# Rows of x gathered ahead into a ring of 12 blocks; x copied in pieces of 3.2 KB; spline factors formed in layer 0

## The edit

The index `inI` gets a semaphore, and POOL gathers blocks 0 to 9 already in `setup`, while the other engines prepare; the ring `gx0` of 12 blocks lies in `HDW`, which nothing uses before `place`. `layer0` gathers block n + 10 and adds block n - 2 in step n. ScalarE issues the copy of x once the indices have landed, ahead of that of `attr16` and not after the shifted tables; x goes in 4000 pieces of 3.2 KB (before 160 of 80 KB), `attr16` in 1000 pieces (before 100). The 16 operations that form `basis` move from `setup` to blocks 8, 16, 24 and 32 of `layer0`; in `setup` the small operations on sigma and mu come ahead of the last tables.

```diff
-XP = 160
+XP = 4000
+XRING, AHEAD = 12, 10
...
+def fetch_x(e, g, i):
+
+    r = i % XRING
+    for q in range(Q):
+        e.indirect_dma_start(g["gx0"][:, r, q, :], None, g["a"]["x"], index_column(g["inI"], i, q)).then_inc(g["gotx"][r], 16)
+
+
+def factors3(g):
+
+    HS = g["HS"]
+    return (HS[:, 0:3 * ROWS].rearrange("p (d r) -> p d r", d=3),
+            HS[:, 3 * ROWS:9 * ROWS].rearrange("p (w d r) -> p w d r", w=2, d=3))
...
@@ setup, ScalarE (ACT) @@
-            e.wait_ge(s["shift"], 32)
-            e.dma_start(g["attr16"][0:E, :].rearrange("(p n) f -> p (n f)", p=100), a["attr16"].rearrange("(p n) f -> p (n f)", p=100)).then_inc(s["attr"], 16)
+            e.wait_ge(s["idx"], 16 * 10)
             e.dma_start(g["table"][0:N, :].rearrange("(p n) f -> p (n f)", p=XP), a["x"].rearrange("(p n) f -> p (n f)", p=XP)).then_inc(g["copied"], 16)
+            e.dma_start(g["attr16"][0:E, :].rearrange("(p n) f -> p (n f)", p=1000), a["attr16"].rearrange("(p n) f -> p (n f)", p=1000)).then_inc(s["attr"], 16)
             e.wait_ge(s["vec"], 16 * len(early))
...
@@ setup, GpSimd (POOL) @@
             e.memset(zero[:, :], 0.0).then_inc(s["zero"], 1)
+            e.wait_ge(s["in"], 1)
+            for i in range(AHEAD):
+                fetch_x(e, g, i)
...
@@ setup, VectorE (DVE) @@
-            e.tensor_scalar(g["inI"][:, :], g["dstE"][:, :], float(N - 1), None, ALU.min)
+            e.tensor_scalar(g["inI"][:, :], g["dstE"][:, :], float(N - 1), None, ALU.min).then_inc(s["in"], 1)
...
-            e.wait_ge(s["p3"], 2)
-            for k in range(KS):
-                after(e, s["bk"], k)
-                e.tensor_scalar(bt[:, 0], p3, float(KS - 1), float(-k), ALU.min, ALU.add).then_inc(s["base"], 1)
-                e.wait_ge(s["base"], 3 * k + 1)
-                e.scalar_tensor_tensor(bt[:, 1], bt[:, 0], -1.0, bt[:, 0], ALU.mult, ALU.max).then_inc(s["base"], 1)
-                e.wait_ge(s["base"], 3 * k + 2)
-                e.tensor_scalar(bt[:, 0], bt[:, 1], -1.0, 1.0, ALU.mult, ALU.add).then_inc(s["base"], 1)
-                e.wait_ge(s["base"], 3 * k + 3)
-                e.tensor_scalar(g["basis"][:, :, :, k], bt[:, 0], 0.0, None, ALU.max).then_inc(s["bk"], 1)
-
...
@@ layer0 @@
-        gx = sb(c, "gx", [P, 2, Q, F])
+        gx = g["gx0"]
...
-            lag = 4
-
-            def fetch(i, k):
-
-                after(e, s["xt"], i - 1)
-                for q in range(Q):
-                    e.indirect_dma_start(gx[:, k, q, :], None, a["x"], index_column(g["inI"], i, q)).then_inc(s[f"got{k}"], 16)
+            lag = XRING - AHEAD
+
+            def fetch(i):
+
+                after(e, s["xt"], i - XRING + 1)
+                fetch_x(e, g, i)
...
                 if n >= lag:
                     add(n - lag, n % 2)
-                if n < BLOCKS:
-                    fetch(n, n % 2)
+                if n + AHEAD < BLOCKS:
+                    fetch(n + AHEAD)
...
             def enter(i, k, j):
-                after(e, s[f"got{k}"], 64 * j)
+                e.wait_ge(g["gotx"][i % XRING], 64 * (i // XRING + 1))
                 after(e, s["xe"], i)
-                e.transpose(xd[:, :], gx[:, k, :, :], ident).then_inc(s["xt"], 1)
+                e.transpose(xd[:, :], gx[:, i % XRING, :, :], ident).then_inc(s["xt"], 1)
...
+            p3, bt = factors3(g)
+
+            def factors(i, k, j):
+                n = i // 8 - 1
+                if i % 8 or not 0 <= n < KS:
+                    return
+                after(e, s["bk"], n)
+                e.tensor_scalar(bt[:, 0], p3, float(KS - 1), float(-n), ALU.min, ALU.add).then_inc(s["base"], 1)
+                e.wait_ge(s["base"], 3 * n + 1)
+                e.scalar_tensor_tensor(bt[:, 1], bt[:, 0], -1.0, bt[:, 0], ALU.mult, ALU.max).then_inc(s["base"], 1)
+                e.wait_ge(s["base"], 3 * n + 2)
+                e.tensor_scalar(bt[:, 0], bt[:, 1], -1.0, 1.0, ALU.mult, ALU.add).then_inc(s["base"], 1)
+                e.wait_ge(s["base"], 3 * n + 3)
+                e.tensor_scalar(g["basis"][:, :, :, n], bt[:, 0], 0.0, None, ALU.max).then_inc(s["bk"], 1)
...
-            staged(e, (4, picks), (1, exponent), (3, sums), (2, split), (2, shared), (2, last_part), (1, messages), (3, firsts))
+            staged(e, (4, picks), (1, exponent), (3, sums), (2, split), (2, shared), (2, last_part), (1, messages), (3, firsts), (3, factors))
...
@@ build @@
+        g["gx0"] = g["HDW"][:, 8:8 + XRING // 2].rearrange("p b w c -> p (b w c)").rearrange("p (r q f) -> p r q f", r=XRING, q=Q)
+        g["gotx"] = [nc.alloc_semaphore(f"x_got{r}") for r in range(XRING)]
```

More of the change, by code:

```diff
@@ L300, in setup @@
                               "wT wTc wc wcc sg cc cd raw prow row z zz pcol col cnt tt shift diff part ns prv rr rawb prowb rowb "
-                              "pcj colj pcb colb bwd trb trbc rev")
+                              "pcj colj pcb colb in bwd trb trbc rev")
         zero = sb(c, "zero", [P, P])
@@ L320, in setup @@
         nsE, bE = sb(c, "nsE", [P, ROWS]), sb(c, "bE", [P, ROWS])
-        p3 = HS[:, 0:3 * ROWS].rearrange("p (d r) -> p d r", d=3)
-        bt = HS[:, 3 * ROWS:9 * ROWS].rearrange("p (w d r) -> p w d r", w=2, d=3)
+        p3, _ = factors3(g)
         pt, pw = psum(c, "pt", [P, 2, P]), psum(c, "pw", [P, 2, P])
@@ L598, in _ @@
             e.scalar_tensor_tensor(mu, mu, -1.0, sg, ALU.mult, ALU.mult)
+            e.wait_ge(s["p3t"], 1)
+            for h, p in ((0, pd), (1, pd2)):
+                e.tensor_scalar(p3[:, :, h * HR:(h + 1) * HR], p[:, :, 0:HR], float(KS - 1), 0.0, ALU.mult, ALU.max).then_inc(s["p3"], 1)
+            e.wait_ge(s["rev"], 1)
+            byhalf = g["cntD"][:, :].rearrange("p (h r) -> p h r", h=2)
+            e.tensor_scalar(byhalf, pt[:, :, 0:HR], -1.0, None, ALU.add).then_inc(s["cnt"], 1)
+            e.wait_ge(s["cnt"], 3)
+            e.tensor_tensor(byhalf, byhalf, prv[:, :, 0:HR], ALU.add)
+            e.wait_ge(s["wT"], 1)
+            e.tensor_copy(w1bT[:, :], pw[0:DH, 0, 0:DH]).then_inc(s["wTc"], 1)
+            e.wait_ge(s["wc"], 1)
+            e.tensor_copy(wc, pw[0:DH, 1, 0:DI]).then_inc(s["wcc"], 1)
+            e.wait_ge(s["wc"], 2)
+            e.tensor_copy(bcv, pw[0:DI, 0, 0:1]).then_inc(s["wcc"], 1)
 def layer0(nc, g):
@@ L605, in layer0 @@
     with ExitStack() as c:
-        s = sems(c, nc, "l0", "const bsame blast perm vec wcd same g hit cp pk " + GATHER + " sent row0 row1 att0 att1 " + ln_sems("e")
+        s = sems(c, nc, "l0", "const bsame blast perm vec wcd same g hit cp pk base bk sent row0 row1 att0 att1 " + ln_sems("e")
                  + " xt gau g2 g3 ex m mw hi r1 mid lo sc eq cb ld0 ld ld2 ld3 addi sum av pad")
```

## The program it belongs to

```python
N, F, D, O, E = (100000, 32, 3, 32, 25000)
h = jnp.maximum(_layernorm(x, axis=-1), 0.0)
row, col = src, dst
diff = edge_attr_3[:, None, :] - mu[None, :, :]
gaussian = jnp.exp(jnp.sum(-0.5 * diff ** 2 / (1e-14 + sigma[None] ** 2), axis=-1))
msg = h[col] * gaussian
x = x + (segment_sum(msg, row, N) @ W.T + b)       # layer 0
...
# layer 1, three spline convolutions, uses factors of the edge attributes
v = edge_attr_3 * (KS - 1)                          # KS = 4
basis, wi = products of the distances of v to the knots 0..3
```

## The kernel as it stood

| what | value |
|---|---|
| measured time, median of 3 runs | 4580.8 us (4571.4 to 4586.96) |
| profiled execution: its time, its span | 4598.97 us, 4597.2 us |
| busy in the whole span | DVE 72%, PE 62%, POOL 58%, ACT 32% |
| gathers of layer 0 (L668), 200 | 211.5 us busy, 1058 ns each |
| adds of layer 0 (L676), 200 | 329.7 us busy, 1649 ns each |
| copy of x (12500 KB), issue to landing | 47.8 us, issued at 27.55 us |
| 45 to 70 us: DMA engines' share, rate | 1.01, 337 GB/s |
| 200 to 500 us: busy per 100 us, POOL / DVE / PE | 82 / 65 / 60 us |
| 740 to 750 us: busy of DVE in 10 us | 8.75 us |

### Profiler output for the unedited kernel

The page is one execution under the profiler, slowest core; times in us unless marked ns, Lnnn a source line. Parts: engine busy times, 40 slices in busy tenths (PEclk is TensorE's granted clock), DMA queues, the critical chain, the costliest instruction groups (busy, mean ns, idle before and its releaser), DMA issues. The chain is left out here.

```text
span 4597.2 us, 45855 instructions
## 1 busy us (share of the span) xinstructions
PE 2839.4 (62%) x11009; PEld 1586.8 (35%) x11009; DVE 3293.5 (72%) x7249; ACT 1467.6 (32%) x3159; POOL 2658.9 (58%) x2658
## 2 busy tenths in 40 slices
PE   2665654545567774777647776556477667668753
PEld 1444443222223233333333333333233232256643
DVE  3666664676679988899888888656488688767521
ACT  1555543333322222333223332223143343323221
POOL 1888886777721116555465655756455354477476
PEclk9955555777689998999889999656588788889877
DMA  6333332343322211444314442499664474389300
GB/s 186 50 47 48 49 46 37 99 108 101 97 74 67 67 54 37 66 64 66 52 36 68 71 66 54 41 62 64 66 79 78 58 74 79 53 36 37 18 11 10
DMA packets 371099, 284.81 MB, mean 62 GB/s; under 512 B 127330, under 2 KB 369924, under 8 KB 370151
## 3 DMA queue, kind: packets, MB, share of 16 engines
q0 software_dynamic: 92896, 35.52, 23.9%
q1 hardware_dynamic: 275678, 229.23, 17.2%
q10 hardware_dynamic: 2264, 17.12, 1.1%
HBM read 165.54 MB, written 132.81 MB: 65 GB/s over the span
## 5 line engine op out<-in xcount | busy, mean ns | idle before, releaser
L201 POOL DMA_INDIRECT gx<-runs,ptrI x800 | 757.7, 947 | 504.5 <-issue 218.4
L1123 PE MATMUL py<-Wl,TT 128*128 128x512 f32 x1200 | 631.2, 630 | 30.0 <-DVE prod L1213 30.0
L1070 POOL TENSOR_TENSOR zv<-zv,yz 128x500 f32<-128x500 f32 x150 | 186.5, 1244 | 620.9 <-DVE zv L1200 498.3
L188 POOL DMA_INDIRECT gx<-runs,ptrI x400 | 382.2, 955 | 141.0 <-issue 94.3
L1213 DVE TENSOR_TENSOR prod<-py,cf 128x512 f32<-128x512 f32 x600 | 409.0, 682 | 25.1 <-PE py L1123 22.2
L1222 DVE TENSOR_REDUCE msg<-prod 128x32 f32<-128x512 f32 x600 | 407.8, 680 | 20.6
L676 POOL DMA_INDIRECT table<-av,ai x200 | 329.7, 1649 | 96.0 <-issue 60.0
L173 DVE RECIPROCAL sd<-sd 128x256 f32<-128x256 f32 (+1 forms) x150 | 222.3, 1482 | 183.1 <-ACT sd L110 182.7
L1123 PEld LDWEIGHTS py<-Wl,TT 128*128 128x128 f32 x1200 | 209.0, 203 | 241.0 <-ACT TT L1157 95.2
L668 POOL DMA_INDIRECT gx<-in_x,inI x200 | 211.5, 1058 | 127.0 <-issue 118.3
L722 PE MATMUL ps<-MSG,G 100*128 100x257 bf16 (+2 forms) x1200 | 228.1, 378 | 63.2 <-ACT found L768 63.2
(11 more groups left out here) (389 smaller groups left out, 7490.1 us busy)
## 6 DMA issues: line engine op xcount, KB each, us to landing
yz<-yf SPq DMA_DIRECT2D x150, 250.0 KB, 2.9
yf<-zv SPq DMA_DIRECT2D x150, 250.0 KB, 2.4
runs<-ag SPq DMA_DIRECT2D x300, 64.0 KB, 1.6
gx<-runs,ptrI POOLq DMA_INDIRECT x1200, 4.7
row<-srcflat SPq DMA_DIRECT2D x200, 64.0 KB
xi<-xsd SPq DMA_DIRECT2D x100, 128.0 KB, 10.5
table<-in_x ACTq DMA_DIRECT2D x1, 12500.0 KB, 47.8
tb<-table SPq DMA_DIRECT2D x50, 250.0 KB
```

The lines of the kernel that those rows point to most:

```text
L188: e.indirect_dma_start(dst[:, k, q, :], None, src, index_column(table, i, q)).then_inc(s[f"got{k}"], 16)
L201: e.indirect_dma_start(dst[:, r, q, :], None, src, index_column(table, i, q)).then_inc(s[f"got{r}"], 16)
L1070: e.tensor_tensor(zv[:, k], zv[:, k], yz[:, k], ALU.add).then_inc(s["zy"], 1)
L1123: e.matmul(py[bank[q]][:, :], TT[:, k, q, :], Wl[:, :, :], start=True, stop=True).then_inc(s["y"], 1)
```

## Measured

The kernel now needs 0.56% less time.

The changed kernel took 4556.46 us (median of 9 runs, 4544.6 to 4566.56) against 4580.8 us before (9 runs, 4571.4 to 4589.38): a ratio of 0.9944, 95% interval 0.9933 to 0.9954, so 21 to 31 us less. The two profiled spans differ by 54 us (4597.2 and 4542.8), but only some 28 of these belong to the change: layer 1's placing stage starts 27.7 us earlier, and no line after it is touched. The rest came in later stages that are the same in both, and the two profiled executions are not typical: the one before took 4598.97 us, more than any of its nine timed runs, and the one after 4544.6, the least of its nine. The medians of the timed runs differ by 24 us.

A forecast was written before the change was run, and what follows sets the result against it. GpSimd's issues were taken to bound layer 0, where the change acts. 4580.8 us, less 28 for the shorter loop, plus 3 for a later first add, gave 4556 us, with a range of 4537 to 4576.

The forecast's parts named there:

- The main cause: Layer 0's loop: GpSimd bounds it, and the change takes ten blocks of gathers out; 28 us less.
- forty moved gathers: Layer 0's loop: 40 issues of 1.24 us cost 50 us, but the gain was put at 28 us.
- this term: Layer 0's loop: 38 x 13.3 + 12 x 9.8 = 623 us instead of 651, 28 us less.
- What ends setup: End of setup: GpSimd's 40 gathers, at 1.25 to 1.3 us each, end it at 71 to 73 us, not 49.1.
- moving the factors out of setup: Spline factors, moved into layer 0: they cost VectorE 10 us where it has slack.
- The start of the loop: Start of layer 0: attribute loads take perhaps 12 us in place of 34; first add at 108 to 118 us.
- The way to the slower side: Setup: copies sharing DMA engines badly hold it until 105 us, first add 45 us late: 4598 us; slower had chance 0.06.

## Review

### Why the time came out as predicted, and which steps did not

**The main cause, forecast rightly.** GpSimd's issues bound layer 0, and the change, which gathers ten blocks already in setup, takes the gathers of eight blocks out of its loop. From the first add at 113.7 us to the start of the last four blocks at 726.05 us GpSimd stood, beyond the gaps of 0.3 us between its issues, only 0.3 us in the kernel before. From the first add to the end of the last the loop went from 651.5 to 614.6 us, 36.9 us less. With the ring cut back to 4 blocks, two of them gathered in setup, and everything else left in, the loop took 656.3 us and the kernel was 0.17% slower than before the change; with the ring of 12 and ten blocks gathered in setup, but the copies, their pieces and the spline factors as before, the loop took 615.1 us and the kernel was 0.46% faster. So the ring, with the gathers in setup, is the cause.

**Why forty moved gathers don't give forty issues.** The prediction set 28 us against the 50 that 40 issues cost, and its sum held both reasons: 38 blocks beside gathers in place of 46, so eight blocks out of the loop and not ten, and each of them priced at the difference between a block with gathers and one without. Before the change 16 gathers were issued ahead of the first add, while GpSimd had nothing to add, and 184 behind it; now 48 and 152. So 32 came out of the loop, not 40. GpSimd's issues and the gaps between them fell by 54 us there, and its waits grew by 17, from 9.8 to 27.1 us. An add waits for the add before it to have landed: beside gathers no such wait stands in the trace, without them GpSimd stands 1.8 to 2.0 us in most blocks, and twice it waited for VectorE, 4.6 and 3.2 us.

**The size of this term was too low, 28 us for 36.9.** The prediction took 13.3 us for a block with gathers and 9.8 for one without, the latter from the last four blocks. Measured were 13.17 and 9.50 us over 38 and 12 blocks. Some 5 of the missing 9 us lie in the 38 blocks with gathers: the mean gather there took 1.052 us in place of 1.066 and the mean add 1.63 in place of 1.65, for a reason that no run shows. Some 3 lie in the 12 without: the last four blocks of the kernel before hold a wait of 5.3 us for VectorE, and twelve blocks now hold 7.8 us of such waits.

**What ends setup was forecast wrongly.** The prediction held that GpSimd's gathers end setup at 71 to 73 us. They were issued by 70.7 us, but setup ended at 76.5 us with VectorE. The prediction had looked at the copy of x only as something that might end late, and not at what is issued beside it: one issue of SyncE's queue was held for 22.4 us and one for 8.6, the shifted tables reached VectorE at 66.6 and not at 27.0 us, and VectorE waited 43.75 us for them. With the spline factors put back behind that point, setup ended 11.2 us later, 10.0 of them for the factors, and the first add came 11.0 us later. It follows that moving the factors out of setup is worth some 10 us, but only because of the early copy (that of x, issued once the indices have landed and not behind the shifted tables); the prediction called it free and no more. With the copies issued behind the shifted tables, as before the change, VectorE is done at 37.7 us without the factors and at 48.3 with them, and layer 0 begins at 87.8 and 87.5 us: there they cost nothing.

**The start of the loop was forecast with the right mechanism and a size that was too small.** Attributes that no longer lie behind the copy were to take 12 us in place of 34 from their issue; they took 15.5. The first add was to come at 108 to 118 us, 3 us later than before in the sum, and came at 121.2, 7.5 us later: layer 0 began 27.4 us later, and its first add came 40.3 us behind that start in place of 60.2. This error and the one in the loop, 4.5 and 9 us, have opposite signs, and 1.7 us more go lost at the end of layer 0. The parts of the trace sum to 27.7 us where 25 were forecast and the timed runs show 21 to 31. That the median is the forecast one to half a microsecond is luck.

**The way to the slower side** was that copies and gathers share the DMA engines badly and hold setup until 105 us. Something of the kind happened, in a small transfer's issue and to 76.5 us only.

The Trainium skill, DMA: Bandwidth & Descriptors, section Queues, rings and completion order, has each DMA engine take turns between queues by whole packets, typically some 9 to 17 descriptors each. No run here shows turns or packets. What the trace shows is the issue of a small write that stood for 22.4 us while the copy filled the engines. With the copy behind the shifted tables, pieces of 80 KB and of 3.2 KB let layer 0 begin at the same time (87.5 and 87.8 us); an early copy in pieces of 80 KB was not run, so whether the hold depends on them is open.

**What stays open.** With ten blocks gathered beside a copy issued behind the shifted tables, the engines met at 83.3 us, 12 us after GpSimd's last issue and 46 us after VectorE's last operation. Much is ruled out. It is not the end of the issues: that came at 71.0 us, in the changed kernel at 70.7, and there layer 0 began at 81.0. It is not the copy of `attr16`, which landed at 35.6 us. And it is not the copy of x: in a run with two blocks gathered in setup it was in flight until 75.7 us, and layer 0 began at 51.9. The landing of the last gather fits: it came at 81.7 us, and layer 0 began 6.1 us later; with pieces of 80 KB and the factors in setup it came at about 81.2, and layer 0 began 6.3 us later; in the changed kernel it came at 72.2 us, ahead of VectorE's end. So it looks as if a stage's end waits for GpSimd's gathers to land. No run changed the landing alone, so this is an inference. The 7 us that the early copy is worth at the first add are measured; that they are this wait is part of the same inference.

### What to carry to other kernels

Where one engine's issues bound a loop, move the part of them that needs nothing of the loop into a stage in which this engine idles; but price the gain with the period that the loop has without them, landing included, and not with the issues' own time. Before a large copy is moved earlier, list every small transfer that will be issued beside it and see which of them another engine waits for: here one stood on the path, and setup ended 5.8 us after GpSimd's last issue. Work behind such a wait has lost its slack: here moving it was worth some 10 us, and nothing where the wait was gone. And count the issues that leave the loop, not those that are moved: of 40, eight had cost nothing where they were.

### What the runs showed of the hardware that was not expected

- A small write (the first of two of `sameflat`, 100 rows of 128 bf16 values, 25.6 KB) whose issue takes 0.34 us took 22.4, 24.5, 23.8 and 21.8 us to issue in the four kernels with the early copy, and 0.34 to 0.83 us in the four kernels whose copy started behind it. It is the issuing queue that stands, and everything behind it in the same queue; with the next issue, held for 7.8 to 10.6 us, it stood until 0.5 to 1.6 us after the copy had landed. Eight gathers beside the copy (24.5 us) did as much as forty.
- The copy isn't the only thing beside which an issue stands: in layer 0 of the changed kernel, with the copy over, one of four issues of `att` took 4.1 us.
- GpSimd's issues beside the same copy weren't held: nearly all took 0.94 us with a gap of 0.30 us, at a DMA share of 1.0.
- The copy of 12,500 KB took 42.7 us when it ran from 10 us on and 48.5 us from 28 us on, with pieces of 3.2 KB and gathers beside it; with 80 KB it took 48.2 us. The gathers cost it little: 44.3 us with eight gathers in setup where 42.7 were measured with forty, and 47.7 with eight where 48.2 were with forty.
